# Middle attention layer: the weighted sums in two halves, the projections dealt anew over 24 units, earlier splits, statistics slice by slice

### What does this kernel compute?

```python
h = jnp.maximum(_layernorm(x, axis=-1), 0.0)
x = x + _L1_gnn_ref(h, Wq, bq, Wk, bk, Wv, bv, Wf, bf, adj)

def _L1_gnn_ref(seq_inputs, Wq, bq, Wk, bk, Wv, bv, Wf, bf, graph_mask):
    q = _heads(seq_inputs @ Wq + bq)
    k = _heads(seq_inputs @ Wk + bk)
    v = _heads(seq_inputs @ Wv + bv)
    scores = jnp.einsum('bhqd,bhkd->bhqk', q, k) / np.sqrt(HEAD_SIZE)
    bias = jnp.where(graph_mask, 0.0, NEG)[:, None]
    probs = jax.nn.softmax(scores + bias, axis=-1)
    ctx = jnp.einsum('bhqk,bhkd->bhqd', probs, v)
    ctx = ctx.transpose(0, 2, 1, 3).reshape(seq_inputs.shape[0], seq_inputs.shape[1], H)
    return ctx @ Wf + bf
```

### Which lines change?

The order of the tasks becomes hT hT hT q k v q k v v q v k, and the units in which they stand move. `context` is called twice, for two of the four slices of nodes each, in two successive units (12 and 13, 20 and 21, 4 and 5); the copy of its result and the output projection follow one unit later. The split of a q or a k stands one unit after its task, where it stood two units after; the doubling of the low part of k stands two units after, where it stood three. The layer statistics of the next graph take one of four slices in each of units 3 to 6, with the aggregation in unit 6, where all stood in unit 3; normalisation follows in units 8 and 9. The bias on the residual input moves from unit 16 to unit 20.

```diff
--- before.py
+++ after.py
@@ -44,21 +44,22 @@
 UNITS = MH * NT
 MPAIRS = MH // 2
 
-MTASKS = (("hT", 0), ("hT", 1), ("hT", 2), ("q", 0), ("k", 0), ("v", 0), ("v", 1), ("q", 1),
-          ("k", 1), ("v", 2), ("v", 3), ("q", 2), ("k", 2))
+MTASKS = (("hT", 0), ("hT", 1), ("hT", 2), ("q", 0), ("k", 0), ("v", 0), ("q", 1), ("k", 1), ("v", 1), ("v", 2),
+          ("q", 2), ("v", 3), ("k", 2))
 MT = len(MTASKS)
 SPLIT = tuple(n for n, (kind, c) in enumerate(MTASKS) if kind in "qk")
 
 
-TASK_AT = {10: 0, 11: 1, 12: 2, 13: 3, 14: 4, 16: 5, 17: 6, 18: 7, 19: 8, 23: 9}
+TASK_AT = {11: 0, 12: 1, 13: 2, 14: 3, 15: 4, 16: 5, 17: 6, 18: 7, 19: 8, 22: 9}
 LATE_AT = {0: 10, 1: 11, 3: 12}
 M_FIRST = 6
-AT_STATS = 3
+STATS_AT = {3: 0, 4: 1, 5: 2, 6: 3}
+AT_AGGR = 6
 TURN = 3
 AT_PV = 9 + TURN
-OUT_AT = {6: 0, 7: 1, 8: 2, 9: 3}
+OUT_AT = {7: 0, 8: 1, 9: 2, 10: 3}
 CUT = 11
-AT_X = 16
+AT_X = 20
 
 
 def program(nc, x, adj, adj_t, gat_w, gat_wsd, gat_bias, wq, wk, wv, wf, mha_bias, mha_bf, out):
@@ -625,19 +626,21 @@
                         last = nc.tensor.transpose(pt_ps[u % 2][:, k * P:(k + 1) * P], probs[:, u % 3, k * P:(k + 1) * P], ident[:, :])
                     last.then_inc(m_turned, 1)
 
-                def context(i, s, q):
-
-                    pe.wait_ge(m_probT_ready, i * UNITS + 8 * q + 8)
-                    if q == 0:
-                        pe.wait_ge(m_task_free, i * MT + MTASKS.index(("v", NT - 1)) + 1)
-                    pe.wait_ge(m_ctx_ready, i * MPAIRS + q + 1)
-                    for k in range(NT):
+                def context(i, s, q, half_of):
+
+                    if half_of == 0:
+                        pe.wait_ge(m_probT_ready, i * UNITS + 8 * q + 8)
+                        if q == 0:
+                            pe.wait_ge(m_task_free, i * MT + MTASKS.index(("v", NT - 1)) + 1)
+                        pe.wait_ge(m_ctx_ready, i * MPAIRS + q + 1)
+                    for k in (2 * half_of, 2 * half_of + 1):
                         for a in range(2):
                             h = 2 * q + a
                             last = nc.tensor.matmul(ctx_ps[64 * a:64 * a + 64, :], mv_tile[:, s, k, h * MD:(h + 1) * MD],
                                                     probT[:, (s + q) % 2, a, k, :], start=k == 0, stop=k == NT - 1,
                                                     tile_position=(0, 64 * a))
-                    last.then_inc(m_pv_done, 1)
+                    if half_of:
+                        last.then_inc(m_pv_done, 1)
 
                 def project(i, t):
                     if t == 0:
@@ -674,15 +677,16 @@
                         turn_probs(i, u - TURN)
                     elif prev:
                         turn_probs(i - 1, u - TURN + UNITS)
-                    if u >= AT_PV and (u - AT_PV) % 8 == 0:
-                        context(i, s, (u - AT_PV) // 8)
-                    elif prev and (u + UNITS - AT_PV) // 8 == 2 and (u + UNITS - AT_PV) % 8 == 0:
-                        context(i - 1, 1 - s, 2)
+                    if u >= AT_PV and (u - AT_PV) % 8 < 2:
+                        context(i, s, (u - AT_PV) // 8, (u - AT_PV) % 8)
+                    elif prev and (u + UNITS - AT_PV) // 8 == 2 and (u + UNITS - AT_PV) % 8 < 2:
+                        context(i - 1, 1 - s, 2, (u + UNITS - AT_PV) % 8)
 
                 def drain(i, s):
                     for u in range(UNITS - TURN, UNITS):
                         turn_probs(i, u)
-                    context(i, s, 2)
+                    context(i, s, 2, 0)
+                    context(i, s, 2, 1)
                     for t in range(NT):
                         project(i, t)
 
@@ -934,18 +938,18 @@
                     exp(i, u)
 
                     for due, n in tuple(TASK_AT.items()) + tuple(LATE_AT.items()):
-                        if MTASKS[n][0] != "k" or (due + 3) % UNITS != u:
+                        if MTASKS[n][0] != "k" or (due + 2) % UNITS != u:
                             continue
-                        if n in TASK_AT.values() and due + 3 < UNITS:
+                        if n in TASK_AT.values() and due + 2 < UNITS:
                             if nxt:
                                 double_low(i + 1, n)
                         elif prev:
                             double_low(i, n)
-                    if not prev and u >= 3 and M_FIRST + u - 3 < MT and MTASKS[M_FIRST + u - 3][0] == "k":
-                        double_low(i, M_FIRST + u - 3)
-                    if nxt and u == AT_STATS + 2:
+                    if not prev and u >= 2 and M_FIRST + u - 2 < MT and MTASKS[M_FIRST + u - 2][0] == "k":
+                        double_low(i, M_FIRST + u - 2)
+                    if nxt and u == AT_AGGR + 2:
                         normalize(i + 1, 1 - s, range(2))
-                    if nxt and u == AT_STATS + 3:
+                    if nxt and u == AT_AGGR + 3:
                         normalize(i + 1, 1 - s, range(2, NT))
                     if nxt and u in TASK_AT:
                         empty(i + 1, 1 - s, TASK_AT[u])
@@ -953,9 +957,9 @@
                         empty(i, s, LATE_AT[u])
                     if not prev and u + M_FIRST < MT:
                         empty(i, s, M_FIRST + u)
-                    if u >= AT_PV and (u - AT_PV) % 8 == 0:
+                    if u >= AT_PV and (u - AT_PV) % 8 == 1:
                         copy_ctx(i, (u - AT_PV) // 8)
-                    elif prev and u == AT_PV + 16 - UNITS:
+                    elif prev and u == AT_PV + 17 - UNITS:
                         copy_ctx(i - 1, 2)
 
                 mha_units(act, pre, at, lambda i, s: copy_ctx(i, 2))
@@ -991,11 +995,18 @@
             last.then_inc(const_step, 1)
 
             def ln_stats(s, loads, n, stats_done, aggr_done, var_done):
-
-                dve.wait_ge(x_in[s], loads)
-                for t in range(NT):
+                slice_stats(s, loads, range(NT), stats_done)
+                aggregate(n, stats_done, aggr_done, var_done)
+
+            def slice_stats(s, loads, tiles, stats_done):
+                if tiles[0] == 0:
+                    dve.wait_ge(x_in[s], loads)
+                for t in tiles:
                     last = nc.vector.bn_stats(st6[:, t, :], xin[:, s, t, :])
-                last.then_inc(stats_done, 1)
+                if tiles[-1] == NT - 1:
+                    last.then_inc(stats_done, 1)
+
+            def aggregate(n, stats_done, aggr_done, var_done):
                 dve.wait_ge(stats_done, n)
                 met(dve)
                 for t in range(NT):
@@ -1169,17 +1180,17 @@
                     if prev and u in OUT_AT:
                         residual(i - 1, OUT_AT[u])
 
-                    if nxt and TASK_AT.get(u - 2) in SPLIT:
-                        split(i + 1, TASK_AT[u - 2])
-                    if prev and TASK_AT.get(u - 2 + UNITS) in SPLIT:
-                        split(i, TASK_AT[u - 2 + UNITS])
-                    if prev and LATE_AT.get(u - 2) in SPLIT:
-                        split(i, LATE_AT[u - 2])
-                    if not prev and M_FIRST + u - 2 in SPLIT and u >= 2:
-                        split(i, M_FIRST + u - 2)
-                    if nxt and u == AT_STATS:
-                        stats(i + 1, 1 - s)
-                    if nxt and u == AT_STATS + 1:
+                    if nxt and TASK_AT.get(u - 1) in SPLIT:
+                        split(i + 1, TASK_AT[u - 1])
+                    if prev and LATE_AT.get(u - 1) in SPLIT:
+                        split(i, LATE_AT[u - 1])
+                    if not prev and M_FIRST + u - 1 in SPLIT and u >= 1:
+                        split(i, M_FIRST + u - 1)
+                    if nxt and u in STATS_AT:
+                        slice_stats(1 - s, 8 * (i + 1 + before - (1 - s)) + 16, range(STATS_AT[u], STATS_AT[u] + 1), m_stats_done)
+                    if nxt and u == AT_AGGR:
+                        aggregate(i + 2, m_stats_done, m_aggr_done, m_var_ready)
+                    if nxt and u == AT_AGGR + 1:
                         neg_mean(i + 1)
 
                 def drain(i, s):
```

### What did one profiled run look like?

One profiled execution on the slowest core, in us unless ns is written; L12 is line 12 of the kernel. 1 busy time (PEld: TensorE's weight loads), 2 busy tenths in 40 slices (PEclk: granted clock), 3 DMA queues, 4 the chain that ended last, 5 costly groups with the idle time before them and its releaser, 6 DMA issues.

```text
span 3460.9 us, 56766 instructions
## 1 busy us (share of the span) xinstructions
PE 3231.0 (93%) x18528; PEld 1542.6 (45%) x18528; DVE 2747.5 (79%) x5099; ACT 1779.3 (51%) x3249; POOL 1684.8 (49%) x924
## 2 busy tenths in 40 slices
PE   6999999986999999999999799999999999999996
PEld 3444444433555555555555344444443444444442
DVE  4998999984667667767676398999888999988986
ACT  3445445434666566666665254454544445454552
POOL 3556566652333333333333245666655566665555
PEclk9999999997999999999999899999999999999998
DMA  2233333212000100010010223332223333222331
GB/s 104 96 116 116 116 116 116 93 67 85 31 31 31 61 31 31 31 61 31 31 45 23 102 108 117 116 116 91 95 102 133 119 117 116 92 95 102 116 104 65
DMA packets 136247, 291.31 MB, mean 84 GB/s; under 512 B 7008, under 2 KB 115936, under 8 KB 117664
## 3 DMA queue, kind: packets, MB, share of 16 engines
q1 hardware_dynamic: 130096, 280.11, 23.3%
q10 hardware_dynamic: 6000, 9.54, 0.8%
HBM read 238.11 MB, written 51.51 MB: 84 GB/s over the span
## 4 chain that ended last, share of the span: by engine, by line
PE 63%; DVE 6%; issue 3%; ACT 3%; DMA 0%; POOL 0%; DVEq 0%; POOLq 0%; SPq 0%; ACTq 0%
PE bank L472 13%; PE bank L502 9%; PE bank L505 8%; PE bank L604 7%; PE bank L637 5%; PE bank L616 5%; DVE wts L1031 5%; PE bank L625 4%; PE bank L597 4%; PE bank L647 4%; PE bank L527 2%; PE bank L466 1%; PE bank L478 1%; ACT hb L723 1%; PE bank L482 1%
## 5 line engine op out<-in xcount | busy, mean ns | idle before, releaser
L1031 DVE SCALAR_TENSOR_TENSOR wts<-vb,ucol,bank 128x512 f32<-128x512 f32 x2304 | 1528.8, 738 | 128.4 <-PE bank L505 110.2
L472 PE MATMUL bank<-wcat,hnT 128*128 128x384 f32 x2304 | 805.7, 496 | 3.3 <-ACT hnT L719 1.6
L502 PE MATMUL bank<-wts,negm 128*32 128x512 f32 x4608 | 680.8, 603 | 63.7 <-DVE wts L1031 55.8
L505 PE MATMUL bank<-wts,negm 128*3 128x512 f32 x4608 | 673.0, 596 | 0.0
L472 PEld LDWEIGHTS bank<-wcat,hnT 128*128 128x128 f32 x2304 | 419.9, 190 | 412.0 <-issue 127.1
L1321 POOL TENSOR_SCALAR hn<-ex,rinv 128x512 f32<-128x512 f32 x384 | 265.3, 692 | 672.0 <-DVE rinv L1133 408.8
L1141 DVE COPY wts<-bank 128x512 f32<-128x512 f32 x384 | 260.4, 679 | 174.3 <-PE bank L625 173.9
L1239 POOL TENSOR_TENSOR gate<-zb,zbias 128x1536 f32<-128x1536 f32 x48 | 167.8, 3496 | 409.4 <-ACT zb L727 409.4
L913 ACT ACTIVATE ex<-o,nmax 128x512 f32<-128x512 f32 x384 | 275.8, 718 | 151.4 <-DVE nmax L1125 136.1
L1125 DVE CUSTOM_DVE_ANT_0 o<-bank,negm 128x512 f32<-128x512 f32 x384 | 263.7, 687 | 65.8 <-PE bank L616 46.3
L505 PEld LDWEIGHTS bank<-wts,negm 128*3 128x3 f32 x4608 | 133.1, 86 | 362.6 <-issue 362.6
(11 more groups left out here) (97 smaller groups left out, 4365.4 us busy)
## 6 DMA issues: line engine op xcount, KB each, us to landing
vb<-vd SPq DMA_DIRECT2D x144, 1024.0 KB, 8.2
out<-res SPq DMA_DIRECT2D x64, 768.0 KB, 9.6
xin<-out SPq DMA_DIRECT2D x44, 768.0 KB, 8.7
maskb<-adj_t SPq DMA_DIRECT2D x48, 256.0 KB, 5.6
res<-out SPq DMA_DIRECT2D x16, 768.0 KB, 4.6
xin<-x SPq DMA_DIRECT2D x14, 768.0 KB, 8.8
maskb<-adj SPq DMA_DIRECT2D x16, 256.0 KB, 6.3
xin<-out ACTq DMA_DIRECT2D x4, 768.0 KB, 6.5
```

The lines of the kernel that those rows point to most:

```text
L472: last = nc.tensor.matmul(bank[:, 0:D], hnT[:, c, n * P:(n + 1) * P], wcat[:, c, cols], start=c == 0, stop=c == KC - 1)
L502: nc.tensor.matmul(acc[32 * q:32 * q + 32, :], vals[:, s, t, Q * g + q, :], wts[:, v % 2, tt, q, :], start=t == 0, stop=t == NT - 1, tile_ ...
L505: last = nc.tensor.matmul(den[32 * q:32 * q + GROUPS, :], dden[:, s, t, Q * g + q, 2 - g:5 - g], wts[:, v % 2, tt, q, :], start=g == 0 and ...
L1031: last = nc.vector.scalar_tensor_tensor(out=wts[:, v % 2, tt, q, :], in0=vb[:, Q * g + q, :], scalar=ucol[:, s, t, Q * g + q:Q * g + q + 1 ...
```

### What were the times without the change?

| what | value |
| --- | --- |
| median of 3 runs | 3463.11 us |
| profiled execution, its own time | 3462.71 us |
| profiled execution, its span | 3460.9 us |
| busy TensorE / VectorE / ScalarE / GpSimd, whole span | 93% / 79% / 51% / 49% |
| granted TensorE clock, mean | 0.986 |
| from 1000 to 1800 us: TensorE busy | 779.23 of 800 us |
| from 1000 to 1800 us: VectorE busy | 551.11 of 800 us |
| one graph of the middle layer (from a q split at 1214.83 us to the next at 1283.88 us) | 69.05 us |

### What was expected?

TensorE was taken as the bound, busy 779 of 800 us in the middle layer, so only waits could go. Terms -20 + 9 + 10 + 5 gave about +4 us: 3466 us, range 3448 to 3482 us.

### Did it help?

Run time went up by 0.59%.

The changed kernel took 3484.63 us, the median of six runs from 3481.02 to 3486.07 us, beside 3463.44 us before. The ratio is 1.0059 with a 95% interval from 1.0047 to 1.0071: slower by about 21 us.

The account below looks back on a forecast made before the run.

Parts of the forecast that it names:

- the old wait: Middle layer, once a graph: first v projection waits for the split of q; removing it saves 16 us, perhaps 20.
- a new wait of the second q projection behind the split of k: Second q needs k's bank, ready after 4.3 us against TensorE's 3.7 us: 0.6 us a graph, 9 us.
- the halves of the weighted sums: Scores behind weighted sums take 0.66 us for 0.46 us, three times more a graph: 0.6 us, 10 us in all.
- scores late behind the statistics: Units 7 and 8: TensorE waits for masked scores, VectorE delayed by split and statistics; 0.3 us a graph, 5 us.
- the strongest way to the other side: VectorE keeps ahead, pauses after halves overlap weight loads at no cost, only the wait for k remains: 3452 us.

### Why was the prediction wrong?

The prediction was 3466 us, with 3448 to 3482 us as its range, from four terms: -20 us for the old wait, that of the first v projection behind the split of q; +9 us for a new wait of the second q projection behind the split of k; +10 us for the halves of the weighted sums; +5 us for scores late behind the statistics. It gave a chance of 0.30 to no change and of 0.38 to slower; the kernel took 3484.6 us, 0.6% slower. The gain was sized about right. What failed is the three costs: put at 0.6 + 0.6 + 0.3 = 1.5 us a graph, they measured 0.94 + 1.05 + 0.9 = 2.9 us, the third of them at another instruction than was forecast, and the cost at the start of the loop body was left out.

**The main cause is the halving of the weighted sums, with the copy and the output projection that it puts one unit later.** With only this part taken out of the change the kernel took 3461.4 us beside 3465.1 us before, and with only this part put into the old kernel it took 3502.6 us beside 3465.2 us. All other parts together are worth 0.07 us a graph, since they take away one wait and put others in its place. Within this part, the halving alone is shown by the trace and not by the time: with the sums whole again, but copy and projection left one unit later, a graph took 0.64 us less and the kernel 3483.6 us, as good as unchanged. And the part is not the only way to the loss: with the halves kept, and the split of k released after two of ScalarE's four copies, the kernel took 3466.6 us. The loss is what 2.9 us of costs leave of a gain of 1.48 us, so either edit takes away enough.

Step by step, for a graph without the start of the loop body in it (67.09 us before, 68.45 us after, +1.36 us):

- *The old wait.* The first v projection of a graph started 0.96 us late, and it and the next one took 2.20 us where 1.94 us is the time of one whose weights were loaded ahead: 0.96 + 2 x 0.26 = 1.48 us are gone. This term was right: some 22 us over the layer, put at 20.
- *The halves.* This step failed in size. It counted the longer score behind each half, 0.66 us for 0.46 us, and took the two halves to last as long as the whole. Two halves with their scores take 2 x (1.87 + 0.66) = 5.06 us; the whole sum, its score and another score took 3.58 + 0.66 + 0.47 = 4.71 us. So a halving costs 0.35 us, three of them 1.05 us a graph and not 0.6. With the sums whole again in place, two of these showed as 0.64 us less a graph. The sums run as two heads side by side in 64 columns each, and the scores use the full width. The Trainium skill, "TensorEngine Tiling (Array Packing)", section Key Properties, says that a change of tiling mode, not merely of tile, drains TensorE; the trace agrees in that the cost comes at every change between the two, 0.35 us for each pair of changes more. No run here changes the tiling, so that the drain is the reason is not shown.
- *The wait for the split of k.* The place was right, and the wait nearly, 0.67 us for 0.6 us. Left out was what it does to the weights, though the same was counted on the side of the gain: behind the wait the q projection takes 2.84 us for 2.57 us because its weights could not be loaded ahead, 0.94 us in all. It comes from ScalarE: VectorE stands 1.6 us ahead of the split for ScalarE's copies of k, and 1.4 us of that are the third and fourth copy, 0.69 us each. With the split released after two copies the wait was gone and the kernel took 3466.6 us, 18 us less.
- *The output projection.* The prediction saw here scores late behind the statistics, by 0.3 us. It was the projection that came late, by 0.9 us, because the copy of the weighted sum stands on ScalarE behind the doubling of k, that behind an exponential, that behind masked scores, and those behind the split that waits for ScalarE's copies of k. With sums, copy and projection back in their old units this wait was gone.

The sum is -1.48 + 1.05 + 0.94 + 0.9 = +1.41 us, beside 1.36 us measured.

Two terms were missing. The start of the loop body, which comes in every second graph, costs 2.72 us more than in the other graphs (71.17 - 68.45), where it cost 1.96 us (69.05 - 67.09). The last output projection now stands in the unit right ahead of it, and VectorE's pause there, in which it waited for nothing that the profile shows, grew from 2.1 to 2.8 us on average (12.8 and 17.0 us in six). With the projections in their old units the pause was 2.2 us (12.9 us in six). And behind three of the six longer waits TensorE's granted clock fell. The changed kernel in stretches of 3 us (stretch, length, busy time of PE, PEld, DVE, ACT, POOL, granted clock, DMA share, GB/s):

```profile
993.00:996.00 3.00, 1.09 (x9) 0.79 (x7) 0.33 (x1) 0.00 (x0) 0.00 (x0) 1.00 0.66 243
996.00:999.00 3.00, 2.57 (x14) 1.64 (x16) 3.00 (x12) 2.27 (x6) 1.39 (x2) 0.81 0.28 44
999.00:1002.00 3.00, 3.00 (x10) 0.81 (x7) 0.63 (x2) 1.03 (x3) 2.60 (x2) 0.62 0.89 319
1002.00:1005.00 3.00, 3.00 (x18) 1.40 (x17) 1.38 (x4) 0.60 (x1) 0.69 (x1) 1.00 0.85 279
```

TensorE stood idle for 2.33 us up to 996.43 us, and then ran partly at the lower of its two levels, 1.2 for 2.4 GHz (0.81 and 0.62 are means of a stretch over both). A graph with such a fall took 72.4 to 72.7 us for 71.17 us.

Over the 14 distances between the first v projections of successive graphs this adds up: 14 x 1.36 + 6 x 0.76 + 4.3 us for the three falls = 27.9 us, beside 27.6 us between the two traces. The first of these projections moved from 875.93 to 871.28 us, so the start of the layer gave 4.65 us back, and the last from 1827.17 to 1850.13 us, which is the 23 us of the span. Part of what the start gave back is the clock and not the wait: from 830 to 870 us the mean granted clock was 0.87 before and 0.96 after, and 0.87 with the halves alone put into the old kernel.

What the prediction held to be the strongest way to the other side, that halves cost nothing and VectorE keeps ahead, did not happen. That VectorE would stand in the split for ScalarE's copies was seen, but only the scores behind it were priced, and not the row that follows on ScalarE up to the output projection. An attempt to go around the wait for the split of k by a unit without a task between v and the second q only moved it: the scores then waited 0.97 us for VectorE, and the kernel took 3487.6 us.

Three things stay open besides the reason of the 0.35 us: a part of what the halves cost in the old kernel, why VectorE's pause at the loop's start is longer when the residual stands right ahead of it, and why the clock fell behind some of the waits of 2.0 us and more and not behind others.

### What carries over to other kernels?

Cutting a block of TensorE work into halves to even out the units was not free here, 0.35 us a cut, where the block ran in another tiling than its neighbours: price the whole sequence with its neighbours, from rows, for each cut. Moving a step earlier on an engine that runs its units in program order can make that engine wait for the step's producer, as VectorE did for 1.6 us, and everything behind it waits too; release the consumer after the part of the producer that it really reads. Follow each moved copy to the work that stands right ahead of it on its engine, and look what comes to stand at the loop's boundary.

### What did the runs show that was not expected?

- The pause of VectorE at the start of the loop body: 2.1 to 2.2 us with the last output projection a unit further away, 2.8 us in the six kernels in which it stands right ahead of it (16.6 to 17.0 us in six places).
- The granted clock never fell behind the waits at the loop's start before the change, 1.46 to 1.75 us. Behind waits of 2.0 to 2.6 us it fell in some: in three of six in the changed kernel, in all six with whole sums in the first of the two units, in two of six with sums, copy and projections in their old units. With whole sums in the first unit the start of the loop body, falls included, took back about half of the 9 us that the trace showed as won.
- Two quite different edits each gave back nearly the whole loss: sums, copy and projections as before the change, 23 us, and the earlier release of the split, 18 us. What each took away lies partly in one chain through VectorE and ScalarE, so the two need not add up; both together were not run.
